# Routed experts on one Trainium2 core: gate and up products with the weights held in the array and the rows streaming

**Trace summary.** One profiled execution on the slowest core, in us unless ns is written; L12 is line 12 of the kernel. 1 busy time (PEld: TensorE's weight loads), 2 busy tenths in 40 slices (PEclk: granted clock), 3 DMA queues, 4 the chain that ended last, 5 costly groups with the idle time before them and its releaser, 6 DMA issues.

```text
span 1324.8 us, 21799 instructions
## 1 busy us (share of the span) xinstructions
PE 1289.4 (97%) x7080; PEld 642.4 (48%) x7081; DVE 887.1 (67%) x1749; ACT 771.8 (58%) x1164; POOL 385.3 (29%) x625
## 2 busy tenths in 40 slices
PE   7999999999999999999999999899999999999996
PEld 4654333333333333333333333445566777777775
DVE  6788899999999999999999997446322222222221
ACT  4654788888888888888888888431101222222221
POOL 5666122242232322422323224110001333333331
PEclk9999999999999999999999999999999999999998
DMA  8774222433423324334233243373031111221211
GB/s 249 231 236 160 77 77 83 128 98 92 130 82 109 115 83 126 99 87 138 83 110 115 83 125 131 93 288 169 0 124 32 32 32 32 32 33 33 33 32 20
DMA packets 87092, 133.52 MB, mean 101 GB/s; under 512 B 20459, under 2 KB 55019, under 8 KB 85978
## 3 DMA queue, kind: packets, MB, share of 16 engines
q1 hardware_dynamic: 78394, 122.15, 29.8%
q0 software_dynamic: 7296, 9.97, 4.6%
q10 hardware_dynamic: 1312, 0.27, 0.1%
HBM read 84.36 MB, written 47.55 MB: 100 GB/s over the span
## 4 chain that ended last, share of the span: by engine, by line
PE 87%; DMA 2%; DVE 1%; SPq 1%; issue 1%; POOL 1%; ACT 0%; POOLq 0%; ACTq 0%; DVEq 0%
PE ps L789 17%; PE ps L948 14%; PE ps L769 13%; PE ps L668 13%; PE ps L961 7%; PE ps L900 5%; PE ps L911 4%; PE ps L772 3%; PE ps L680 2%; PE ps L972 2%; PE ps L676 2%; PE ps L743 1%; PE ps L672 1%; DMA o_parts<-work 1%; DMA arena<-rowst 1%
## 5 line engine op out<-in xcount | busy, mean ns | idle before, releaser
L1427 DVE TENSOR_REDUCE mx<-ps 128x1 f32<-128x512 f32 (+3 forms) x960 | 594.1, 652 | 45.4 <-PE ps L668 18.4
L1132 ACT ACTIVATE arena<-ps 128x1024 f32<-128x1024 f32 (+1 forms) x512 | 480.2, 988 | 66.7 <-PE ps L769 59.0
L789 PE MATMUL ps<-arena 128*32 128x512 f32 (+3 forms) x2048 | 272.3, 565 | 2.2 <-POOL arena L1325 1.7
L1325 POOL TENSOR_SCALAR_AFFINE_SELECT arena<-arena 128x128 f32<-128x128 f32 x256 | 74.8, 292 | 491.0 <-ACT arena L1132 484.8
L769 PE MATMUL ps<-arena 98*128 98x512 bf16 x624 | 197.8, 380 | 1.3 <-DMA arena<-rowst 1.2
L668 PE MATMUL ps<-arena 96*128 96x512 bf16 x576 | 197.3, 382 | 0.5 <-DVE mx L1427 0.5
L948 PE MATMUL ps<-arena,work 128*128 x608 | 186.4, 460 | 0.5 <-issue 0.5
L1737 DVE TENSOR_TENSOR work<-work,ps 128x352 f32<-128x352 f32 x76 | 39.6, 521 | 179.1 <-ACT work L1208 179.1
L948 PEld LDWEIGHTS ps<-arena,work 128*128 128x128 f32 x608 | 112.5, 190 | 57.4 <-issue 1.1
L1208 ACT ACTIVATE work<-ps 128x352 f32<-128x352 f32 x76 | 35.2, 463 | 164.6 <-PE ps L948 164.6
L1374 POOL DMA_INDIRECT out<-bv,slot_table x38 | 59.8, 1575 | 207.3 <-DVE bv L1743 198.8
(11 more groups left out here) (178 smaller groups left out, 1482.2 us busy)
## 6 DMA issues: line engine op xcount, KB each, us to landing
arena<-in_experts SPq DMA_DIRECT2D x8, 2176.0 KB, 16.2
o_parts<-work SPq DMA_DIRECT2D x63, 256.0 KB, 2.9
arena<-k_parts SPq DMA_DIRECT2D x48, 198.1 KB, 3.1
arena<-k_parts SPq DMA_DIRECT2D x48, 132.1 KB, 2.8
k_parts<-work SPq DMA_DIRECT2D x16, 300.0 KB, 3.6
q_parts<-work SPq DMA_DIRECT2D x12, 384.0 KB, 2.9
arena<-q_parts SPq DMA_DIRECT2D x48, 96.0 KB, 2.2
work<-recip_rows SPq DMA_DIRECT2D x16, 256.0 KB
```

Source lines behind the costliest of these rows:

```text
L789: mm = pe.matmul(ps[32 * q:32 * q + VW, 6, first:T], vst[:, r % VR, TT + kt if cross else kt, :], pr[:, c0:c0 + T - first], start=(phase = ...
L1132: act.activation(pr[:, c0:c0 + n], ps[:, 2 * (g % 2):2 * (g % 2) + 2, :].rearrange("p b n -> p (b n)")[:, 0:n], ACT.Exp, scale=SCALE).then ...
L1325: pool.affine_select(out=exps, in_=exps, pattern=[[1, P]], compare_op=ALU.is_ge, fill=0.0, base=0, channel_multiplier=-1).then_inc(S["mask ...
L1427: return dve.tensor_reduce(m, out, AX_X, ALU.max)
```

**Starting point.**

- median of three runs: 1327.48 us
- profiled execution: 1326.6 us, span 1324.8 us
- TensorE matmul, weight load: 1289.4 us (97%), 642.4 us (48%)
- VectorE, ScalarE, GpSimd: 887.1, 771.8, 385.3 us
- routed stage: about 1001 to 1315 us
- gate/up (L948), down (L961), hidden transposes (L972): 186.4, 123.6, 47.8 us summed

**Computes.**

```python
def _expert(h, g, u, d):
    return einsum('...i,hi->...h', silu(h @ g.T) * (h @ u.T), d)

shared_out = _expert(x, sg, su, sd)                 # every token, hidden width I = 704
probs = softmax(x @ wr.T + rb)                      # 7 routed experts
scores, idx = top_k(probs, 2)
scores = scores / scores.sum(axis=-1, keepdims=True)
out = shared_out
for e in range(7):
    out = out + w[..., e:e+1] * _expert(x, rg[e], ru[e], rd[e])   # w: scores placed by idx
return x + tanh(g_ffn) * out
```

**Modification.** The operands of the gate and up products swap: a block of 128 hidden units of the weights is held, and the 128 rows (`xgT`) stream. The result has hidden units on the partitions, so silu and the multiply write `hidT` directly, and the six transposes, ScalarE's copies of them, `gate_s` and `hid` are gone. There are 11 blocks: four of gate into bank 0, four of up into bank 1, and three into bank 2 (gate 512 to 639; gate 640 to 703 beside up 640 to 703; up 512 to 639).

Held weights are read from a fixed place, `gu` and `gu_last`, in the room of the shared expert's up weights. ScalarE copies each slot's gate and up weights there, one slot ahead, as soon as the products that used the room are done. The hidden width is now cut at 128, ..., 640, so the last down product contracts over 64 rows where the pieces were 128, 128, 96 twice. `hidT` has two buffers.

```diff
-CH = I // 2
-CUTS = [(c * CH + i, min(P, CH - i)) for c in range(2) for i in range(0, CH, P)]
+CUTS = [(i, min(P, I - i)) for i in range(0, I, P)]
...
+            def up_part(b, w, out):
+
+                for k in range(2):
+                    mm = pe.matmul(out, w[:, k, :], xgT[:, b, k, :], start=(k == 0), stop=(k == 1))
+                return mm
+
+            def up_main(i, b, j):
+
+                if j == 0:
+                    pe.wait_ge(S["xT_ready"], i + 1)
+                    if not (isinstance(i, int) and i == 0):
+                        pe.wait_ge(S["h2_done"], i * 2)
+                pe.wait_ge(S["copied"], i * 3 + (j + 1))
+                for it in range(HALF):
+                    mm = up_part(b, gu[:, j, :, it * P:(it + 1) * P], ps[:, j, it * P:(it + 1) * P])
                 mm.then_inc(S["up2_mm"], 1)
...
+            def up_last(i, b):
+
+                pe.wait_ge(S["copied"], i * 3 + 3)
+                for n in range(3):
+                    mm = up_part(b, gu_last[:, :, n * P:(n + 1) * P], ps[:, 2, n * P:(n + 1) * P])
+                mm.then_inc(S["up2_mm"], 1)
...
-            def turn_hidden(i):
-
-                for c in range(2):
-                    pe.wait_ge(S["h2_done"], i * 2 + (c + 1))
-                    bank = ps[:, 6, :] if c == 0 else ps7
-                    for n, (i0, m) in enumerate(CUTS[3 * c:3 * c + 3]):
-                        mm = pe.transpose(bank[0:m, n * P:(n + 1) * P], hid[:, c, i0 - c * CH:i0 - c * CH + m], ident[:, :])
-                    mm.then_inc(S["h_turned"], 1)
...
+            def turn(i, b, ahead=True):
+
+                up_main(i, b, 0)
+                e = expert_of(i - 1)
+                up_main(i, b, 1)
+                up_last(i, b)
                 if ahead:
                     turn_rows(i + 1, 1 - b)
-                down(i - 1, e_before, 0)
-                e_next = expert_of(i + 1) if ahead and b else None
-                down(i - 1, e_before, 1)
-                turn_hidden(i)
-                return e_next
+                for half in range(2):
+                    down(i - 1, 1 - b, e, half)
...
+            def copy_main(e, j):
+
+                act.activation(gu[:, j:j + 1, :, :], gu_of[:, bass.ds(e, 1), j, :, 0:HALF * P], ACT.Copy).then_inc(S["copied"], 1)
+
+            def copy_last(e):
+
+                w = HALF * P
+                act.activation(gu_last[:, :, 0:P + REST].unsqueeze(1), gu_of[:, bass.ds(e, 1), 0, :, w:I], ACT.Copy)
+                act.activation(gu_last[:, :, P + REST:2 * P].unsqueeze(1), gu_of[:, bass.ds(e, 1), 1, :, w + P:I], ACT.Copy)
+                act.activation(gu_last[:, :, 2 * P:3 * P].unsqueeze(1), gu_of[:, bass.ds(e, 1), 1, :, w:w + P], ACT.Copy
+                               ).then_inc(S["copied"], 1)
+
+            def turn(i, b, ahead=True):
+                if ahead:
+                    e = expert_of(i + 1)
+                act.wait_ge(S["up2_mm"], i * 3 + 1)
+                act.activation(hidT[:, b, 0:HALF, :].rearrange("p i t -> p (i t)"), ps[:, 0, :], ACT.Silu).then_inc(S["silu2_done"], 1)
+                if ahead:
+                    copy_main(e, 0)
+                    act.wait_ge(S["up2_mm"], i * 3 + 2)
+                    copy_main(e, 1)
+                act.wait_ge(S["up2_mm"], i * 3 + 3)
+                act.activation(hidT[:, b, HALF:IT, :].rearrange("p i t -> p (i t)"), ps[:, 2, 0:2 * P], ACT.Silu
+                               ).then_inc(S["silu2_done"], 1)
+                if ahead:
+                    copy_last(e)
...
-            def hidden(i):
-
-                for c in range(2):
-                    dve.wait_ge(S["silu2_done"], i * 2 + (c + 1))
-                    dve.tensor_tensor(hid[:, c, :], gate_s[:, c, :], ps[:, 2 * c + 1, 0:CH], ALU.mult).then_inc(S["h2_done"], 1)
+            def hidden(i, b):
+
+                dve.wait_ge(S["silu2_done"], i * 2 + 1)
+                dve.wait_ge(S["up2_mm"], i * 3 + 2)
+                first = hidT[:, b, 0:4, :].rearrange("p i t -> p (i t)")
+                dve.tensor_tensor(first, first, ps[:, 1, :], ALU.mult).then_inc(S["h2_done"], 1)
+                dve.wait_ge(S["silu2_done"], i * 2 + 2)
+                dve.tensor_tensor(hidT[0:REST, b, WHOLE, :], hidT[0:REST, b, WHOLE, :], ps[REST:P, 2, P:2 * P], ALU.mult)
+                dve.tensor_tensor(hidT[:, b, 4, :], hidT[:, b, 4, :], ps[:, 2, 2 * P:3 * P], ALU.mult).then_inc(S["h2_done"], 1)
```

More of the change, by code:

```diff
@@ L335, in program @@
         xgT = work[:, 0:4 * P].rearrange("p (b k t) -> p b k t", b=2, k=2)
-        gate_s = work[:, 4 * P:4 * P + I].rearrange("p (c i) -> p c i", c=2)
-        hid = work[:, 4 * P + I:4 * P + 2 * I].rearrange("p (c i) -> p c i", c=2)
-        hidT = work[:, 4 * P + 2 * I:4 * P + 2 * I + IT * P].rearrange("p (i t) -> p i t", i=IT)
+        hidT = work[:, 4 * P:4 * P + 2 * IT * P].rearrange("p (b i t) -> p b i t", b=2, i=IT)
+        gu_of = weights[:, :, 0:4 * I].rearrange("p e (j k i) -> p e j k i", j=2, k=2)
+        HALF = WHOLE - 1
+        gu = weights[:, SHARED, 0:4 * HALF * P].rearrange("p (j k i) -> p j k i", j=2, k=2)
+        gu_last = weights[:, SHARED, 4 * HALF * P:4 * I].rearrange("p (k i) -> p k i", k=2)
         names = ("loaded first_load early late masks_load x_first seq1 seq2 seq3 setup_done ln_done std_ready sqrt_done prep_mm prep_freed hi_done mid_done "
@@ L345, in program @@
                  "shared_load routed_load route_load up_mm silu_done h_done down_mm acc_done gathered0 gathered1 turned xT_ready "
-                 "up2_mm silu2_done h2_done h_turned hT_ready down2_mm y_ready scattered based routed").split()
+                 "copied up2_mm silu2_done h2_done down2_mm y_ready scattered based routed").split()
         S = {n: sem(n) for n in names}
@@ L939, in turn_rows, with down @@
                 mm.then_inc(S["turned"], 1)
-            def up(i, b, e, c):
-                if c == 0:
-                    pe.wait_ge(S["xT_ready"], i + 1)
[L945 to L949, removed]
-                mm.then_inc(S["up2_mm"], 1)
-            def down(i, e, half):
+            def up_part(b, w, out):
[4 more added lines that the diff above has]
+                if j == 0:
+                    pe.wait_ge(S["xT_ready"], i + 1)
+                    if not (isinstance(i, int) and i == 0):
[3 more added lines that the diff above has]
+                    mm = up_part(b, gu[:, j, :, it * P:(it + 1) * P], ps[:, j, it * P:(it + 1) * P])
+                mm.then_inc(S["up2_mm"], 1)
+            def up_last(i, b):
[3 more added lines that the diff above has]
+                mm.then_inc(S["up2_mm"], 1)
+            def down(i, b, e, half):
                 if half == 0:
-                    pe.wait_ge(S["hT_ready"], i * 2 + 2)
+                    pe.wait_ge(S["h2_done"], i * 2 + 2)
                     if not (isinstance(i, int) and i == 0):
@@ L960, in down @@
                     o = 4 * I + it * C
-                    mm = pe.matmul(ps[:, 4, 0:C], hidT[0:m, it, :], weights[0:m, bass.ds(e, 1), o:o + C],
+                    mm = pe.matmul(ps[:, 4, 0:C], hidT[0:m, b, it, :], weights[0:m, bass.ds(e, 1), o:o + C],
                                    start=(it == 0), stop=(it == IT - 1))
@@ L1026, in _ @@
             pe.wait_ge(S["routed_load"], 16 * NE)
-            e = expert_of(0)
-            for c in range(2):
-                up(0, 0, e, c)
+            up_main(0, 0, 0)
+            up_main(0, 0, 1)
+            up_last(0, 0)
+            e = expert_of(NSLOT - 1)
             pe.wait_ge(S["acc_done"], B)
             turn_rows(1, 1)
-            turn_hidden(0)
             with pe.Fori(0, NSLOT // 2 - 1) as i:
[L1034 to L1038, removed]
+                turn(i * 2 + 1, 1)
+                turn(i * 2 + 2, 0)
+            turn(NSLOT - 1, 1, ahead=False)
             for half in range(2):
-                down(NSLOT - 1, e, half)
+                down(NSLOT - 1, 1, e, half)
         @block.scalar
@@ L1202, in _ @@
             act.activation(slot_weight[:, :], ps7[:, NSLOT:2 * NSLOT], ACT.Copy).then_inc(S["table_out"], 1)
[L1205 to L1214, removed]
@@ L1216, in _, with expert_of @@
-            turn(0)
-            with act.Fori(1, NSLOT) as i:
-                turn(i)
+            def expert_of(i):
+                return act.value_load(tile_expert[0:1, bass.ds(i, 1)], min_val=0, max_val=NE - 1)
+            def copy_main(e, j):
[6 more added lines that the diff above has]
+                               ).then_inc(S["copied"], 1)
@@ L1221, in _ @@
+            act.wait_ge(S["routed_load"], 16 * NE)
+            e = expert_of(0)
+            copy_main(e, 0)
+            copy_main(e, 1)
+            copy_last(e)
+            turn(0, 0)
+            with act.Fori(0, NSLOT // 2 - 1) as i:
+                turn(i * 2 + 1, 1)
+                turn(i * 2 + 2, 0)
+            turn(NSLOT - 1, 1, ahead=False)
         @block.gpsimd
@@ L1746, in turn @@
             def turn(i, b, first):
-                hidden(i)
```

(5 more changed lines are left out.)

5 lines of the change are left out of this document (removed).

**After the run.** The kernel needs nearly the same time, 0.29% less.

Twenty runs of the changed kernel have a median of 1323.66 us, twenty of the kernel before 1327.85; the ratio is 0.9971, with a 95% interval of 0.9961 to 0.9980. The forecast was 0.28% less; by this ratio it is 0.29% less.

What follows compares the result with a forecast made beforehand. TensorE's stream was taken as the bound: per slot +0.17 for pairs, -0.65 for transposes, +0.39 for the cut, so 8.21 becomes 8.11; with the ends -3.8 us, a median of 1323.7, range 1319.3 to 1330.

Steps and rivals of the forecast that it cites:

- TensorE's stream bounds the stage: Routed stage, about 1001 to 1315 us: TensorE's own stream sets the time; 38 slots of 8.21 us, forecast to become 8.11.
- A pair costs 0.1117, paced by the load: Gate/up products: 44 pairs of one weight load and its matmul, 0.1117 us apart, 4.91 a slot against 4.74 before.
- Loads in the open: Rival, chance 0.01: gate/up weight loads do not overlap matmuls, some 0.217 a pair, +175 us, about 1499.
- Going to and from 64 rows costs 0.39: Down products: the new 64-row piece adds 0.39 us a slot, half going in and half coming out.
- The copies stay hidden: ScalarE's weight copies: about 4.2 of 8.11 us a slot in all, with 1.25 spare before TensorE waits.
- The rival's mechanism: Late copies, chance 0.12: large copies over 1.9 each make TensorE wait, 0.6 in each of 37 slots, 1345 us.
- The ends: Outside the 36 middle periods: slot 0 to 1 gives -0.2; the last slot +0.36, -0.65 and +0.19.
- The other three terms of that slot: Last slot: first change of cut +0.19, shorter wait before the last down products -0.65, their own change of cut +0.19.
- The rival at 0.114 a pair: Gain eaten, chance 0.16: gate/up pairs 0.114 apart instead of 0.1117 leave no gain, 1327.5 us.
- Slower by smaller gaps: Rival, chance 0.05: register-valued waits and an address load between halves cost 0.2 to 0.4 in 37 slots, 1331 to 1338.

**Why the prediction was right, point by point.**

- *TensorE's stream bounds the stage.* Shown: four transposes less gave 0.438 a slot, and ScalarE's work of 34.0 or of 9.1 us in 50, where the changed kernel has 23.4, left the slot as it was.
- *A pair costs 0.1117, paced by the load.* Shown: 0.1116 in the trace, unchanged with a shorter stream, 0.109 with a shorter load.
- *Loads in the open*, the last rival: the Trainium skill's rule (TensorE: Matmul & The Clock Gate, "What overlaps and what doesn't") that a load runs beside a matmul only in another row group does not hold for this kernel: 44 loads of 128 rows lie 0.1116 apart among matmuls of 128 rows.
- *Going to and from 64 rows costs 0.39.* Shown: 0.391 by removal. This is the step on which the forecast hung: without it I would have forecast some 15 us more gain. It was read from products of another part of the kernel that happened to have the new cut.
- *The copies stay hidden.* Shown for the changed kernel. The reserve was worked out a little wrong in its parts. I took copies on ScalarE as 1.02 each plus register work, where those that follow each other are 0.94 apart, and the edge I put at 1.9 each. The runs put it at about 1.97: four distances of 0.94 are 3.76, and then 0.41 were left between the row copy and the next load, of which the hand-over takes 0.23 (1206.90 to 1207.13 in the run with three copies), so 3.94 for both. The rival's mechanism is real, with the price worked out from the spare: six distances of 0.94 are 5.64, 1.70 past 3.94, and 1.71 was measured.
- *The ends.* Their sum came out, their parts less well. Slot 0 to 1 gave 0.41 and not 0.2: from the last gate/up pair to slot 1 it took 1.88 (1007.19 to 1009.07) where I had about 2.0, as the row copy starts 0.20 after a multiply that is busy 0.29, and the hand-over was put too high. The last slot cost 0.03 where I had a gain of 0.10: its gate/up products took 0.28 more and not 0.17, because they come behind a 64-row pair too, and half of the price for coming out of 64 rows falls between their first pair and their second (0.214, and 0.112 in a stream). The other three terms of that slot came out within 0.03. The scatter's landing took 0.15 that was not in the sum.
- *The rival at 0.114 a pair*, which would have eaten the gain, did not occur: with ScalarE's copies, with twice the large ones and with hardly any the pairs' median distance is the same 0.112.
- *Slower by smaller gaps* did not occur either: in slots 1 to 37 no distance between the 44 pairs is over 0.112, except the first, which holds the way out of 64 rows.

The closeness of the total (3.8 forecast; 3.81 in the stage, 4.2 between medians) is better than the working deserves: 36 periods of 0.10 are 3.6, where the sum has 3.5, and the misses at the ends nearly cancel (-0.21, +0.13, +0.15). The uncertainty of the medians' ratio alone is 0.1%, or 1.3 us.

**What to carry to other kernels.**

Price an operand swap by distances between starts, on every engine, and look for the new shape elsewhere in the same trace: the counting products gave the pair's price and the shared expert's products gave the price of the cut. When an f32 contraction leaves a rest of 64 rows between 128-row products, padding it with zero weights to 96 or 128 is worth trying; here it brought 20 us in routed and shared products together, nearly five times the change itself. A slot whose busiest engine is at 100% before and after has to be compared by its period, since busy shares stay the same.

**What was not expected of the hardware.**

- ScalarE's activations of 1024 f32 columns overlap by 0.1: 1.05 busy, 0.94 from start to start; 512 columns are busy 0.60 and released the next after 0.50 (1207.34 to 1207.84).
- With TensorE idle for 1.64 ahead of each slot of 9.8, the granted clock fell to the 1.2 GHz level in 11 of 37 slots, each then 1.2 to 1.6 longer; without those waits it stayed at 1.00 in the stretches of the stage. A wait that is worth 1.7 by the timeline of an undisturbed slot cost 2.2 on the average.
